# A two-layer block on eight cores: products of constants at TensorE's waits in the opening, and an expert moved from the third head to the first

**Profiler page.** The page is one execution under the profiler, slowest core; times in us unless marked ns, Lnnn a source line. Parts: engine busy times, 40 slices in busy tenths (PEclk is TensorE's granted clock), DMA queues, the critical chain, the costliest instruction groups (busy, mean ns, idle before and its releaser), DMA issues.

```text
span 387.6 us, 5137 instructions; the slowest of 8 cores (380.9 to 387.6 us)
## 1 busy us (share of the span) xinstructions
PE 363.3 (94%) x1679; PEld 296.8 (77%) x1679; DVE 257.6 (66%) x468; ACT 210.0 (54%) x386; POOL 213.8 (55%) x268
## 2 busy tenths in 40 slices
PE   5998799999899999999999999998999899999993
PEld 4785687787688787787787787786698688888882
DVE  5378766775685776776775785785568969453434
ACT  3347654764564665565664664652768535445431
POOL 2673849857539539538639539436013357645631
PEclk9588899999999999999999999999999999999998
DMA  5403415605713902803802803504002184655201
GB/s 157 108 3 93 120 56 148 145 20 179 224 46 94 235 12 50 260 4 55 257 2 87 224 3 79 193 2 122 2 0 83 44 258 150 199 168 136 96 0 54
DMA packets 17498, 40.37 MB, mean 104 GB/s; under 512 B 2528, under 2 KB 3264, under 8 KB 17472
## 3 DMA queue, kind: packets, MB, share of 16 engines
q1 hardware_dynamic: 17472, 40.05, 36.1%
HBM read 39.40 MB, written 0.64 MB: 103 GB/s over the span
## 4 chain that ended last, share of the span: by engine, by line
PE 53%; DVE 18%; ACT 14%; DMA 5%; issue 4%; POOL 4%; SPq 1%; DVEq 0%; POOLq 0%
PE ring_ps L133 12%; PE ring_ps L135 11%; PE ring_ps L134 11%; PE acc_ps L133 5%; PE acc_ps L134 4%; PE acc_ps L135 4%; ACT scratch L894 3%; DMA scratch<-gates 2%; DVE one_ps L1278 2%; ACT scratch L911 2%; ACT scratch L915 2%; POOL w_lo L1521 2%; ACT ring_ps L929 2%; DVE h_lo L1318 2%; ACT y_hi L921 2%
## 5 line engine op out<-in xcount | busy, mean ns | idle before, releaser
L1521 POOL TENSOR_TENSOR w_lo<-w_raw,w_hi 128x512 fp32r<-128x512 f32 (+2 forms) x65 | 89.0, 1373 | 37.3 <-ACT w_hi L843 33.8
L133 PE MATMUL ring_ps<-xn_hi,w_hi 128*128 128x512 f32 (+1 forms) x208 | 82.4, 396 | 4.9 <-DVE h_lo L1318 4.8
L135 PE MATMUL ring_ps<-xn_hi,w_lo 128*128 128x512 f32 (+1 forms) x208 | 80.8, 389 | 0.0
L134 PE MATMUL ring_ps<-xn_lo,w_hi 128*128 128x512 f32 (+1 forms) x208 | 80.8, 388 | 0.0
L133 PEld LDWEIGHTS ring_ps<-xn_hi,w_hi 128*128 128x128 f32 x208 | 39.5, 190 | 15.3 <-DVE h_lo L1318 8.1
L904 ACT ACTIVATE a_hi<-ring_ps 128x512 fp32r<-128x512 f32 (+2 forms) x48 | 25.2, 525 | 45.0 <-DVE ring_ps L1267 44.9
L135 PEld LDWEIGHTS ring_ps<-xn_hi,w_lo 128*128 128x128 f32 x208 | 39.4, 189 | 8.4
L134 PEld LDWEIGHTS ring_ps<-xn_lo,w_hi 128*128 128x128 f32 x208 | 39.5, 190 | 6.6
L1604 POOL TENSOR_TENSOR scratch<-scratch 128x512 f32<-128x512 f32 x16 | 21.8, 1361 | 28.2 <-ACT scratch L935 25.9
L1509 POOL CAST w_hi<-w_raw 128x512 fp32r<-128x512 f32 (+1 forms) x43 | 27.9, 649 | 15.6 <-DMA w_raw<-in_w_e 7.6
L1267 DVE TENSOR_TENSOR ring_ps<-ring_ps,scratch 128x512 f32<-128x512 f32 (+2 forms) x48 | 27.6, 604 | 13.2 <-PE ring_ps L135 13.2
(11 more groups left out here) (243 smaller groups left out, 860.8 us busy)
## 6 DMA issues: line engine op xcount, KB each, us to landing
scratch<-gates SPq DMA_DIRECT2D x24, 512.0 KB, 5.7
w_raw<-in_w_e SPq DMA_DIRECT2D x34, 256.0 KB, 4.3
w_raw<-in_w_e SPq DMA_DIRECT2D x20, 384.0 KB, 3.3
w_raw<-in_w_qk SPq DMA_DIRECT2D x8, 384.0 KB, 5.2
wc_raw<-in_w_c SPq DMA_DIRECT2D x8, 256.0 KB, 3.6
scratch<-g_rows SPq DMA_DIRECT2D x7, 256.0 KB, 6.3
w_raw<-in_w_v SPq DMA_DIRECT2D x4, 256.0 KB, 4.1
w_raw<-in_w_mix SPq DMA_DIRECT2D x3, 256.0 KB, 4.0
```

Of the source, the lines that this page charges most:

```text
L133: pe.matmul(out, w_hi, x_hi, start=first, stop=False)
L134: pe.matmul(out, w_hi, x_lo, start=False, stop=False)
L135: return pe.matmul(out, w_lo, x_hi, start=False, stop=last)
L1521: ins = pool.tensor_tensor(w_lo[:, p % W_SLOTS, there], w_raw[:, p % RAW_SLOTS, there], w_hi[:, p % W_SLOTS, there].bitcast(F32), ALU.subt ...
```

**Old kernel.**

- time, median of 3 runs (lowest to highest): 389.42 us (389.13 to 389.43)
- profiled execution: its time / its span (core 0, the slowest): 389.35 us / 387.6 us
- busy share PE, DVE, ACT, POOL: 94%, 66%, 54%, 55%
- spans of cores 0 to 7: 387.6, 385.2, 381.5, 386.4, 386.0, 380.9, 384.0, 386.7 us
- their mean granted TensorE clock: 0.969, 0.981, 0.991, 0.979, 0.981, 0.994, 0.982, 0.981
- load of two experts' gates, issue to landing (median): 5.7 us

**Reference program.**

```python
x = L0_attn_hidden_states                      # (8, 512, 256), one row of 8 per core
xn = _layernorm(x, axis=-1)
s = _L0_attn_ref(xn, Wq, Wk, Wv, Wg, Wc, bc)   # 8 key heads, 2 query heads each, head size 128
g = _silu(_L0_ffn_ref(xn, Wr, br, W1, W2, Ws1, Ws2))
x = x + s * g
...                                            # a second layer of the same outline

# _L0_attn_ref
qk = einsum('bthd,bshd->bhts', q, k) * scale
a = where(causal, qk ** 2 * exp(logG_t - logG_s), 0)
norm = sum(a, axis=-1) + 1e-06
y = einsum('bhts,bshd->bthd', a, v) / norm
...
# _L0_ffn_ref: 2 shared experts (no gate) and 32 routed ones, 6 chosen for a token
acc += gate[:, e] * square(relu(xf @ w1.T)) @ w2.T
```

**Modification.** Three things. First, `keep_warm` gets a bank to write to and is called in more places: 13 instead of 10 products at the start, 3 between the halves of the tokens' transposes, 2 before the first values, 3 ahead of the decay's sums, and 2 on either side of the gates' transpose in head 0 (`WARM_SCORES` is named but not used). Second, the first tile of values does its high by high products first, before it waits for the low parts. Third, head 0 holds four experts (0, 1, 2, 3) and head 2 four instead of five; in head 0 expert 0's `z` stands after the second tile of the second values, expert 1's `z` after the third, and its norm's low sums are made by TensorE from `a_lo` instead of by GpSimd.

```diff
-FILLED = (" xx x", "xxxxx", "xxxxx", "xxx x", "xxx x", "xxx x", "xxx x", "xxx  ")
+FILLED = ("xxx x", "xxxxx", "xxx x", "xxx x", "xxx x", "xxx x", "xxx x", "xxx  ")
...
-WARM_UP, WARM_NORM = 10, 14
+WARM_UP, WARM_TOKENS, WARM_VALUES, WARM_SUMS, WARM_SCORES, WARM_TURN, WARM_NORM = 13, 3, 2, 3, 6, 2, 14
...
-            def keep_warm(n):
+            def keep_warm(n, to=acc_ps[:, 1, T - P:T]):
                 for _ in range(n):
-                    pe.matmul(acc_ps[:, 1, 0:P], upto[:, :], upto[:, :], start=True, stop=True)
+                    pe.matmul(to, upto[:, :], upto[:, :], start=True, stop=True)
+            def keep_warm_norm(n):
+                pe.wait_ge(decay_raw, TT)
+                keep_warm(n, norm_ps[:, 0:P])
...
                     mm.then_inc(tok_turned, 1)
+                    if t == TT // 2 - 1:
+                        keep_warm(WARM_TOKENS)
...
+            def first_values(bank, tok):
+                pe.wait_ge(xn_hi_ready, 1)
+                pe.wait_ge(w_hi_ready, KC)
+                for k in range(KC):
+                    pe.matmul(bank, xn_hi[:, k, tok], w(w_hi, "v", k, 0, VHALF), start=(k == 0), stop=False)
+                for k in range(KC):
+                    wait_w(pe, "v", k)
+                    pe.matmul(bank, xn_hi[:, k, tok], w(w_lo, "v", k, 0, VHALF), start=False, stop=False)
+                pe.wait_ge(xn_ready, 1)
+                for k in range(KC):
+                    mm = pe.matmul(bank, xn_lo[:, k, tok], w(w_hi, "v", k, 0, VHALF), start=False, stop=(k == KC - 1))
+                return mm
...
             def norm(h, q):
+                if h == 0:
+                    for j, (_, width) in enumerate(CHUNKS):
+                        at = A_AT[j, q]
+                        mm = pe.matmul(norm_ps[:, T - width:T], ones_r[:, :], a_lo[:, at:at + width], start=False, stop=(j == TT - 1))
+                    mm.then_inc(summed, 1)
+                    return
...
-                pe.wait_ge(low_summed, i + 1)
+                pe.wait_ge(low_summed, i - REP + 1)
...
             turn_tokens()
+            keep_warm(WARM_VALUES)
             values(0, [0])
...
             values(0, [3])
+            pe.wait_ge(log_out, 1)
+            keep_warm(WARM_SUMS)
             decay_sums()
...
                 if h == 0:
                     values(1, [2])
-                fill(f[1])
+                fill_z(f[1])
                 if h == 0:
                     values(1, [3])
+                fill_out(f[1])
+                if h == 0:
+                    keep_warm_norm(WARM_TURN)
                     wait_bank("turn", 0)
                     turn_gates(0, weight0, bank("turn", 0))
+                    keep_warm_norm(WARM_TURN)
                 scores(h, 4)
...
                 if h == 0:
                     route0_weights()
-                gate_first(f[0])
+                else:
+                    gate_first(f[0])
                 a_low(h, 0)
                 a_low(h, 1)
                 apply_decay(h, 2)
                 apply_decay(h, 3)
+                if h == 0:
+                    gate_first(f[0])
+                    route0_roots()
                 low_first(f[0])
-                if h == 0:
-                    route0_roots()
...
-                low_sum0(h)
-                low_sum1(h)
+                if h:
+                    low_sum0(h)
+                    low_sum1(h)
```

More of the change, by code:

```diff
@@ L550, in router @@
                     mm.then_inc(log_ready, 1)
+            def first_values(bank, tok):
[10 more added lines that the diff above has]
+                return mm
             def values(part, tiles):
                 for t in tiles:
-                    pe.wait_ge(xn_ready, t * P // TH + 1)
                     n = part * TT + t
@@ L560, in values @@
                     after(pe, v_copied if part else v_ready, t - 1)
[L561 to L565, removed]
+                    tok = slice(t * P, (t + 1) * P)
+                    if n == 0:
+                        mm = first_values(bank, tok)
+                    else:
+                        pe.wait_ge(xn_ready, t * P // TH + 1)
+                        for k in range(KC):
+                            wait_w(pe, "v", part * KC + k)
+                            mm = product3(pe, bank, xn_hi[:, k, tok], xn_lo[:, k, tok], w(w_hi, "v", part * KC + k, 0, VHALF),
+                                          w(w_lo, "v", part * KC + k, 0, VHALF), k == 0, k == KC - 1)
                     mm.then_inc(v_proj, 1)
```

**After the run.** Change in run time: +1.0%.

The changed kernel takes 393.69 us (median of 4 runs), against 389.27 us for the kernel before. The ratio is 1.0104, with a 95% interval of 1.0079 to 1.0129: about 1% slower, where 2% faster was forecast. Three of the four runs lie between 393.46 and 393.87 us; the fourth, 411.11 us, fell in a slower state of one die that any kernel here can meet, and the comparison leaves it out.

A forecast was written before the change was run, and what follows sets the result against it. TensorE was taken to bound the kernel, busy 94% of the span; 389.4 less 6 (opening), 2.7 (head 0's waits) and 1 (clock), plus 2 (gates' trip), was given as 381.3 us, range 378.0 to 386.5.

The forecast's parts named there:

- head 0's gain of 3.7 us: Head 0: waits filled or removed, less four more low products, give 2.7 us; less half clock gives about 1 us.
- 1.85 and 1.28 us: Head 0: expert 0's z fills 1.85 us ahead of third scores; norm no longer waits 1.28 us for GpSimd's sums.
- a microsecond for the clock: Head 0: the half clock behind such waits should shrink too, about 1 us.
- all cores near core 5: Opening: added products close the waits ahead of the clock's fall, so all cores come near core 5: 6 us.
- 6 us for the opening: Opening: full clock on all cores is worth some 6 us, as core 5 ends 6.7 us before core 0.
- The gates' trip, 2 us: Head 0: VectorE waits 1.2 us and more for expert 2's gate, delaying scores' low part for second norm: 2 us back.
- Work for work: Head 2: the expert taken from it costs nothing elsewhere, being only moved.

The follow-up runs named there:

- head 0's part alone: The kernel before with only head 0's changes (four experts, moved products, gates' relu and transpose, low sums by TensorE), opening as before: 395.36 us, ratio 1.0165.
- The opening's part alone: The kernel before with only the opening's new products of constants and the first values' new order, head 0 as before: 387.66 and 388.37 us.

**Why the prediction was wrong.**

The time was forecast at 381.3 us (378.0 to 386.5) and was 393.7 us. The way was wrong too: faster had a chance of 0.93. (The terms as written, 389.4 - 6 - 2.7 - 1 + 2, make 381.7 and not 381.3; that changes nothing in what follows.)

**The main cause.** In head 0 the outer product of expert 0 was put ahead of the gates' transpose and of the fifth scores in TensorE's queue. It accumulates into the banks that hold the last values, and ScalarE copies these only behind the squares of expert 1, which wait for VectorE; VectorE's relu of expert 1 stands behind the routing's roots (`route0_roots`, five small operations, 5.6 us). TensorE stood still for 6.93 us (from 39.6 to 46.5 us) and then ran at half clock to about 50 us. Every core had this wait, of 6.9 to 7.3 us. With that one outer product moved back to the third slot (behind the sixth scores, where the kernel before had it), and nothing else changed, the kernel took 388.4 us instead of 393.7, a ratio of 0.9972 to the kernel before (0.9955 to 0.9989).

**The step that failed: head 0's gain of 3.7 us.** The forecast took the idle times ahead of the old instructions (1.85 and 1.28 us), called them filled or removed, and added a microsecond for the clock. The waits did shrink. What it left out is what the products that were moved up would themselves wait for. The diff showed the move, from the third slot to a place right behind the last values, and the kernel's `out_first` says that expert 0's outer product waits for all four copies of them. In the kernel before the outer product came so late (51.95 us) that this wait never showed, but its trace had the time of the last copy on core 0:

```profile
44.44 0.60 ACT L883 ACTIVATE scratch<-acc_ps 128x512 f32<-128x512 f32 x1
```

That copy ends at 45.0 us, 1.5 us after the fifth scores started there (43.56), and the change puts the product ahead of those scores. In the changed kernel it ended at 46.5 us, behind the squares of expert 1 and, through them, the roots. Measured with the opening as before, head 0's part alone is a loss of about 6 us (395.4 us), where a gain of 1.7 us (3.7 less 2 for the gates) was forecast. The order of ScalarE's work makes up part of the wait: with the copy ahead of expert 1's squares it was 4.3 us (390.6 us in all), with the roots' inputs ahead of expert 0's squares it was 5.0 us (391.1 us).

**A filled wait that moved nothing.** Expert 0's inner product (z) was to win 1.85 us ahead of the third scores. On core 0 they start 4.72 us after the first scores both before and after, as they wait for VectorE's low parts of the scores either way (1.85 us before, 0.48 us after). Filling a wait moves work out of a later stretch; it counts only where TensorE has no wait in that later stretch. Here it had nothing left to do from 39.6 us on.

**The second step that failed: all cores near core 5, 6 us for the opening.** The direction was right and the size was not. The 6 us were read off the gap between cores 0 and 5 of the kernel before. The opening's part alone measured 387.7 and 388.4 us in two runs, 1.6 and 0.9 us below the kernel before (389.25), and the second lies within that kernel's own spread (388.3 to 390.0). On core 0 of the changed kernel the waits in the transposes (1.31 and 0.66 us before) were gone, but the first values still waited up to 1.16 us for GpSimd's low part of the weights, and cores with that wait often went to half clock behind it: cores 0, 2 and 4 had 0.80, 0.71 and 0.50 from 15 to 20 us. The slowest of eight cores sets the time, so one such core is enough. With four more products in that wait, and head 0 as in the kernel before, all eight cores held 1.00 from 10 to 25 us and the kernel took 385.9 us, a gain of 3.5 us. Even then the spans were 380.8 to 383.8 us: the slowest core ended 2.9 us later than core 5 had before (380.9), so one lucky core wasn't a measure for the slowest of eight.

**The gates' trip, 2 us: the mechanism was there, smaller.** On core 0 VectorE waited 0.91 us for expert 2's gate (0.3 to 1.2 us over the cores), and TensorE's wait at the second norm was 1.5 us, for VectorE's low part, against 0.4 us before, for GpSimd. The transpose of the gates had gone out 7.6 us later than before, and the rest of the head with it. With the outer product in the third slot four cores still waited 0.2 to 1.2 us for the gate, but TensorE didn't wait at the second norm on any core. So four experts in head 0 were affordable.

**Work for work.** The expert taken from head 2 was to cost nothing elsewhere, and that held: from head 1's first scores to the end core 0 took 2.3 us less, against about 2.7 us of work removed.

The Trainium skill, "PSUM — Partial Sum Buffer", section "Engine vs sequencer instructions", says that TensorE's matmuls start and complete in program order, and that the queues of the other engines are strictly first in, first out. The trace agrees on both: the fifth scores' operands were ready at 45.3 us and they started at 51.0, behind the product ahead of them, and ScalarE's copy of values that were complete at about 39.6 us started at 45.4.

**What to carry to other kernels.**

- When work is moved up to fill a wait, look up all that it waits for itself, above all who frees the bank it writes, and follow that engine's queue back. In an in-order queue a filler that isn't ready costs everything behind it.
- A wait that is filled is a gain only if TensorE is short of time later. Compare the start of the instruction behind the wait, not the idle time ahead of it.
- Where the slowest of several cores sets the time, a remedy for the clock must hold on every core; look for the longest wait that is left on any of them.

**What the runs showed of the hardware.**

Small operations of VectorE took several times longer beside GpSimd's splitting. The same `TENSOR_SCALAR` of 128x128 in the routing's roots took 0.23 us before, where it fell in a pause of GpSimd (38.73 to 39.41 us), and 1.79 us after, with GpSimd's subtraction under way (39.30 to 41.10). In core 0's timelines, before and after:

```profile
39.24 0.23 DVE L1216 TENSOR_SCALAR rt_masked<-rt_masked 128x128 f32<-128x128 f32 x1
```

```profile
39.40 1.79 DVE L1253 TENSOR_SCALAR rt_masked<-rt_masked 128x128 f32<-128x128 f32 x1
```

The kernel before alone shows the same: two `TENSOR_TENSOR` of 128x128 in its roots took 0.29 us in the pause (from 38.91 us) and 1.90 us (from 40.41 us) beside GpSimd's subtraction of 1.84 us (from 40.32 us). The five operations of the roots took 4.3 us before and 5.6 us after. They took 5.4 us when they were started earlier against GpSimd's work, so this part wasn't removed by any run here. What a free GpSimd would give wasn't tried, so the cause rests on which operations coincide. The Trainium skill, "Trainium Architecture — The Big Picture", section "What this means for kernel authors", says that VectorE and GpSimd share a pair of ports to SBUF under an exclusive lock and not as a split of bandwidth. That agrees with the 1.79 us, about as long as GpSimd's one operation of 1.80 us beside it; no run here separated a lock from another kind of contention.

A second thing was that an idle stretch of about 1.15 us of TensorE in the opening, with work on both sides, was often (not always) followed by half clock: of the 13 cores that waited 1.14 to 1.17 us there, over five profiles without products in that wait, 10 fell. The fall came late: on core 0 the wait ended at 11.5 us, the next 512-column product still took 0.50 us, the router's 16 products from 12.31 us on took 2.34 us (1.87 us on core 1, at full clock), and only from 14.5 us on did a 512-column product take 0.63 to 0.77 us.
